# Routing's token loop in the joint pass of a graph transformer layer, with a reordered fifth and sixth group and a three-part projection

## The chip, the cores and the metric

The kernel runs on one core of a Trainium2 chip. The metric is the device time of one launch in microseconds (us). The core has five engines with a queue each: TensorE (PE, its weight loads shown as PEld), VectorE (DVE), ScalarE (ACT), GpSimd (POOL) and SyncE (SP). Every queue runs in order; a wait on a semaphore holds up all that stands behind it on the same queue. SP issues the plain transfers, POOL the indirect gathers.

## The reference

The input is x of 3125 tokens of 768 values and a graph of 53,125 edges (25,000 edges in both directions and a loop at each token, sorted by destination). Cut to what matters:

```python
xn = layernorm(x)
def gat(x, W, a_src, a_dst, bias, concat):          # two layers: 4 heads of 512, then 1 head of 768
    h = (x @ W).reshape(N, H, C)
    e = leaky_relu((h * a_src).sum(-1)[src] + (h * a_dst).sum(-1)[dst], 0.2)
    ex = exp(e - segment_max(e, dst)[dst])
    alpha = ex / (segment_sum(ex, dst)[dst] + 1e-16)
    return segment_sum(h[src] * alpha, dst) + bias
gnn = gat(elu(gat(xn, W1, ..., b1)), W2, ..., b2)
# attention with random features: 12 heads of 64, 256 features a head
q, k, v = split(xn @ w_qkv.T)
qp = exp(dash(q) - diag(q) - max(dash(q), -1)) + eps      # dash: product with proj_mat
kp = exp(dash(k) - diag(k) - max(dash(k))) + eps
att = (qp @ (kp.T @ v)) / (qp @ kp.sum(0))
x = x + gnn + att @ w_proj.T + b_proj
# 8 experts, the two best of each token
xn2 = layernorm(x);  logits = xn2 @ Wr + br
gates, chosen = top2(softmax(logits));  gates /= gates.sum()
y = sum over the chosen of gate * (gelu(xn2 @ W1[e] + b1[e]) @ W2[e] + b2[e])
out = x + layernorm(y) * ln_g + ln_b
```

## The kernel before, in words

Tokens are worked on in 25 tiles of 128 (the last has 53). The phases follow one another with a barrier between: `phase_q` (first layernorm, key side of the attention), the first graph layer, `phase_f` and `phase_g` (the two products of the graph layers; `phase_g` stores the rows of the second layer's table `tab2`, each with its two edge logits), the joint pass `mix_out` (lines 2051 to 2570, tiles with the prefix m_), `phase_route` (r_), `phase_experts` (e_, 56 tiles of 128 gathered tokens, each of one expert) and `phase_combine` (o_ and z_).

**The joint pass** does two things in one loop over tiles. The attention's query side goes through six groups of two heads: dashes (PE, line 177), maximum (DVE, 2283), exponential (ACT, 2224), turn of the features (PE, 2480), spread, which is the copy out of PSUM with eps added (ACT at 2231 for even groups, DVE at 2296 for odd ones), product with the context (PE, 2492), division (DVE, 2310 and 2316), turn of the result (PE, 2506) and projection (PE, 2518: 12 f32 matmuls for each half of 384 columns), then the residual (DVE, 2303). Dashes, maxima and exponentials run one whole tile ahead. The second graph layer takes 20 gathers of 128 rows of `tab2` a tile (POOL, 2193) into a ring of 36 row slots, forms the edge logits (DVE, 2352 to 2381), their maximum (2385), a turn of it (PE, 2525), shift and exponential, and the edge sums (PE, 2538). Five steps of edge sums stand per tile, and each frees four slots of the ring. In the code of before the edge logits stand in group 3 counted from 0 and the maxima in group 4. The end of a tile is the result (DVE, 2423), which adds the graph layer's part to x, and a store of x as `x2` by SP. POOL adds both layers' biases to x (2199 once, 2205 for each tile) in front of each tile's gathers. `QueryAhead` holds the buffers that are loaded before the pass begins.

**The order** is written out by hand: each engine has a loop over tiles and groups, and semaphores tie them. PE's order within a group is edge sums (group 0), dashes, turns, the product of the group before, turns of the attention (2 and 3), turn of the edge maxima (4), projection halves (4 and 5), edge sums (1 to 3).

**Routing** (2573 to 2897) then loops over the tiles: load of `x2`, moments (DVE, 186 to 189), the reciprocal root of the variance in two steps (POOL, 195 and 197), normalization (DVE, 2725), store of it as `xn2`, six turns (PE, 2851), copies (ACT), narrow products and the logits (PE, 2868). In the same loop the 16 tiles of the experts' second weight come in and are split into a high part (ACT) and a low part (DVE); the loads of the first weight and the constants follow. After the loop a chain, mostly of DVE, finds the two best experts of every token, their places and the lists that the experts gather by (2766 to 2838); one-hot tiles are made by DVE (2620) and, ten of them, by POOL (2677). `phase_experts` (2900) gathers its tokens by POOL (2957) and beside that adds ln_b to x (25 loads, POOL adds and stores as `xs`). `phase_combine` (3108) gathers two expert rows for each token (3151) and loads `xs`, six tiles of which (`REST`) came in during the last expert tiles.

The product in three parts (`product3`, line 138) splits both factors into fp32r high and low parts and adds high x high, high x low and low x high.

Of the kernel before, what the change touches and what calls it, by code (L numbers as in the profile page):

```python
# [47 lines left out]
REST = 6  # L48
# [1623 lines left out]
class QueryAhead:  # L1672
# [5 lines left out]
    def __init__(self, nc, io, dram, keep, s):  # L1678
# [3 lines left out]
        self.ctx, self.diag = s.sb("ctx", [P, CTXW]), s.sb("diag", [P, NT * HEADS])  # L1682
# [28 lines left out]
def phase_g(nc, io, dram, keep, ahead):  # L1711

    NK = HID // P
    with Pool(nc, "g") as s:
# [5 lines left out]
        junk = s.sb("junk", [P, D])  # L1720
        prod = [s.bank(f"prod{i}") for i in range(2)]
        a_in, in_sem, out_sem = s.sem("a_in"), s.sem2("in"), s.sem2("out")
        ones_set, hi_done, lo_done, prod_full, row_done, dot_done = (s.sem(n) for n in (
            "ones_set", "hi_done", "lo_done", "prod_full", "row_done", "dot_done"))
# [8 lines left out]
        def _(sp):  # L1733
# [6 lines left out]
            def load(p, b, first, last):  # L1740
# [59 lines left out]
        def _(dve):  # L1800
# [12 lines left out]
            dve.wait_ge(ones_set, 2)  # L1813

            def step(p, b, first, last):
# [29 lines left out]
def aggregate_general(nc, io, dram, keep, layer):  # L1845
# [10 lines left out]
    with Pool(nc, f"x{layer}") as s:  # L1856
# [9 lines left out]
        res, bias = s.sb("res", [TW, D]), s.sb("bias", [TW, D])  # L1866
# [30 lines left out]
        def _(sp):  # L1897
            with sp.If(too_long(sp)):
                sp.dma_start(ids[:, :], io["node_ids"].partition_broadcast(P)).then_inc(const_in, 16)
                sp.dma_start(pick[:, :], io["head_pick"]).then_inc(const_in, 16)  # L1900
                sp.dma_start(bias[:, :], io["b2"].partition_broadcast(TW)).then_inc(const_in, 16)
# [45 lines left out]
        def _(dve):  # L1947
            with dve.If(too_long(dve)):
                dve.wait_ge(const_in, 48)
# [4 lines left out]
                def before(T):  # L1954
# [11 lines left out]
                    if layer == 2:  # L1966
                        dve.tensor_tensor(res[:, :], res[:, :], bias[:, :], ALU.add).then_inc(state_step, 1)
                    else:
                        dve.sem_inc(state_step, 1)
# [81 lines left out]
def mix_out(nc, io, dram, keep, ahead):  # L2051
# [7 lines left out]
    RING = 36  # L2059
# [4 lines left out]
    with Pool(nc, "m" if merged else "c") as s:  # L2064
        held = ahead if merged else QueryAhead(nc, io, dram, keep, s)
        pj_h, pj_l, ctx, diag, w, qt_l = held.pj_h, held.pj_l, held.ctx, held.diag, held.w, held.qt_l
        qt_h = s.sb2("qt_h", [P, KC, P], F32R)
        qp, qpt = s.sb("qp", [P, HEADS * M]), s.sb2("qpt", [P, 4 * P])
        mx, nb, rdn = s.sb("mx", [P, 2]), s.sb2("nb", [P, HEADS]), s.sb("rdn", [P, HEADS])
        att, at = s.sb2("att", [P, D]), s.sb("at", [P, KC, P])  # L2070
        x = [s.sb(f"x{i}", [P, D]) for i in range(XR)]
        bias, eps = s.sb("bias", [P, D]), s.sb("eps", [P, 1])
        dash, turn = [s.bank(f"dash{i}") for i in range(2)], s.bank("turn")
        num, pj = s.bank("num"), s.bank("pj")
        bias_in = s.sem("bias_in")
# [3 lines left out]
        (eps_set, bias_done, xb_done, dash_full, mx_done, nb_done, exp_done, turn_full, qpa_done, qpd_done, num_full, rdn_done,  # L2079
         att_done, atr_full, at_done, proj_full, res_done) = (s.sem(n) for n in (  # L2080
# [129 lines left out]
        def _(act):  # L2210
            with act.If(mine(act)):
# [39 lines left out]
                for g in range(6):  # L2251
                    exps(0, g)
# [1068 lines left out]
```

## Time and profile before

| | |
|---|---|
| time, median of 3 runs | 3520.78 us (3520.33 to 3523.48) |
| the profiled execution's own time | 3530.35 us |
| its span, first to last instruction | 3528.7 us, mean granted clock of PE 0.930 |
| PE busy | 3074.5 us (87%) |
| DVE busy | 1911.5 us (54%) |
| POOL busy | 1537.3 us (44%) |
| ACT busy | 1131.4 us (32%) |
| DMA | 755.62 MB, mean 214 GB/s |

A busy share is an average over stages with different limits, so the profile is read stage by stage: for each stretch of the span the busy time of each engine with its count of instructions, the granted clock of PE (1.00 is 2.4 GHz, 0.50 is 1.2 GHz), the share in which the DMA engines were busy and what they moved. A row of the timeline is an instruction or a run of like ones: start, length, engine, line, output and inputs, shapes, count, and in brackets the idle time before it with what ended that.

### The profile page before, as it was taken

What the parts mean: (1) busy time and instruction counts of PE and PEld (TensorE: products, weight loads), DVE (VectorE), ACT (ScalarE), POOL (GpSimd) and SP (SyncE); (2) the same over time, 40 slices, a digit from 0 to 9 for tenths busy, and PEclk for the clock granted to TensorE, in tenths of its full rate; (3) what the DMA queues carried; (4) which work ended last, traced back from release to release, by engine and by line L of the source; (5) the groups of instructions that cost most, each with busy time, mean ns of one, the idle gap of its engine ahead of it and who ended that gap; (6) DMA issues with size and microseconds to landing.
All of it is one profiled execution on the core that took longest, in us unless ns stands there. A gap on an engine that the chain in (4) does not pass through costs nothing. (4 is left out here: it accounts for less than half of the span.)

```text
span 3528.7 us, 62778 instructions
## 1 busy us (share of the span) xinstructions
PE 3074.5 (87%) x21762; PEld 2515.1 (71%) x21763; DVE 1911.5 (54%) x4456; ACT 1131.4 (32%) x2421; POOL 1537.3 (44%) x1512
## 2 busy tenths in 40 slices
PE   7985999999999699999799996799999996689930
PEld 6974777777777488899799996566666663489930
DVE  4854666666666454444422222566666664633357
ACT  2323444444344243333412212233333322323321
POOL 1335777777777200000000002777777771333346
PEclk9997999999999799999899997899999997589975
DMA  5746888888888464544565664888888874657777
GB/s 185 233 162 227 269 266 275 270 272 267 274 270 269 130 188 130 141 131 138 170 123 85 88 90 130 290 288 289 290 286 291 288 228 132 222 188 240 242 242 268
DMA packets 276408, 755.62 MB, mean 214 GB/s; under 512 B 86635, under 2 KB 99646, under 8 KB 272902
## 3 DMA queue, kind: packets, MB, share of 16 engines
q1 hardware_dynamic: 178886, 366.15, 35.3%
q0 software_dynamic: 97216, 385.59, 34.1%
q8 instruction: 168, 2.75, 0.3%
q14 instruction: 138, 1.13, 0.1%
HBM read 676.48 MB, written 167.42 MB: 239 GB/s over the span
## 5 line engine op out<-in xcount | busy, mean ns | idle before, releaser
L939 POOL DMA_INDIRECT k_rows<-tab,k_pick x576 | 583.9, 1014 | 227.6 <-issue 162.9
L2193 POOL DMA_INDIRECT m_rows<-tab,a_e x460 | 477.9, 1039 | 148.7 <-issue 137.5
L1394 PE MATMUL k_num<-k_rows,k_wt 128*32 128x384 f32 (+1 forms) x3200 | 283.1, 494 | 15.1 <-ACT k_wt L1034 15.1
L144 PE MATMUL g_prod<-g_w_hi,g_h_h 128*128 128x384 f32 x768 | 258.6, 337 | 10.1 <-DVE g_h_l L1804 10.1
L145 PE MATMUL g_prod<-g_w_lo,g_h_h 128*128 128x384 f32 x768 | 258.2, 336 | 0.0
L146 PE MATMUL g_prod<-g_w_hi,g_h_l 128*128 128x384 f32 x768 | 258.1, 336 | 0.0
L1656 PE MATMUL f_prod<-f_a_h,f_w_hi 128*128 128x512 f32 (+1 forms) x672 | 253.6, 377 | 2.2 <-DVE f_w_lo L1599 2.2
L1658 PE MATMUL f_prod<-f_a_h,f_w_lo 128*128 128x512 f32 (+1 forms) x672 | 246.4, 367 | 0.0
L1657 PE MATMUL f_prod<-f_a_l,f_w_hi 128*128 128x512 f32 (+1 forms) x672 | 246.3, 366 | 0.0
L1768 POOL MEMSET g_row<- 128x1 f32 x2 | 0.1, 100 | 542.3 <-issue 542.3
L2518 PE MATMUL m_pj<-a_w,m_at 128*128 128x384 f32 x600 | 208.4, 498 | 7.8 <-DVE m_x L2303 7.8
L1592 DVE TENSOR_TENSOR f_a_l<-f_turn,f_a_h 128x512 fp32r<-128x512 f32 (+1 forms) x168 | 98.9, 629 | 211.5 <-ACT f_a_h L1559 211.4
L144 PE MATMUL k_gemm<-k_w_hi,k_xt_h 128*128 128x384 f32 x576 | 202.1, 351 | 0.0
L1394 PEld LDWEIGHTS k_num<-k_rows,k_wt 128*32 128x32 f32 x3200 | 94.3, 110 | 146.9 <-issue 122.5
L2173 POOL MEMSET m_eps<- 128x1 f32 x1 | 0.1, 98 | 454.9 <-issue 454.9
L146 PE MATMUL k_gemm<-k_w_hi,k_xt_l 128*128 128x384 f32 x576 | 193.8, 336 | 0.0
L145 PE MATMUL k_gemm<-k_w_lo,k_xt_h 128*128 128x384 f32 x576 | 193.2, 335 | 0.0
L1008 ACT ACTIVATE k_kp<-k_dash,k_nr 128x256 f32<-128x256 f32 x300 | 117.8, 476 | 221.8 <-DVE k_nr L1103 218.6
L2538 PE MATMUL m_out<-m_rows,m_wt 128*32 128x384 f32 x2000 | 183.2, 493 | 0.0
L2224 ACT ACTIVATE m_qp<-m_dash,m_nb 128x256 f32<-128x256 f32 x300 | 125.6, 471 | 159.2 <-PE m_turn L2480 92.1
L2518 PEld LDWEIGHTS m_pj<-a_w,m_at 128*128 128x128 f32 x600 | 113.3, 196 | 81.9 <-DVE m_x L2303 13.0
L2283 DVE TENSOR_REDUCE m_mx<-m_dash 128x2 f32<-128x512 f32 x150 | 103.2, 688 | 102.2 <-PE m_dash L177 99.1
(377 smaller groups left out, 7648.8 us busy)
## 6 DMA issues: line engine op xcount, KB each, us to landing
agg<-k_outb SPq DMA_DIRECT2D x100, 384.0 KB
f_a_in<-agg SPq DMA_DIRECT2D x100, 384.0 KB, 7.4
g_h<-h SPq DMA_DIRECT2D x25, 1024.0 KB, 11.9
ys<-e_y SPq DMA_DIRECT2D x56, 384.0 KB, 3.3
h<-f_e SPq DMA_DIRECT2D x16, 1024.0 KB, 5.2
tab<-q_xn SPq DMA_DIRECT2D x25, 388.5 KB, 5.5
tab<-g_row SPq DMA_DIRECT2D x25, 385.5 KB, 4.6
m_own<-tab SPq DMA_DIRECT2D x25, 385.5 KB, 7.7
```

The costliest lines, as they stand in the source:

```text
L144: pe.matmul(out, x_hi[k], w_hi[k], start=(k == 0), stop=False)
L145: pe.matmul(out, x_hi[k], w_lo[k], start=False, stop=False)
L146: mm = pe.matmul(out, x_lo[k], w_hi[k], start=False, stop=(last and k == n - 1))
L939: pool.indirect_dma_start(rows[:, place(u, n), :], None, dram["tab1"], at, bounds_check=bound, oob_is_err=False).then_inc(rows_in[i], 16)
L1394: mm = pe.matmul(num[i][o, 0:n], wt[u % 2][:, v, o], rows[:, place(u, 2 * (half + v) + g), a:a + n], start=(v == 0), stop=(v == 1), tile_p ...
L1656: pe.matmul(prod[c][:, 0:n], w_hi[:, k, o], a_h[b][:, k, 0:n], start=(k == 0), stop=False)
L1657: pe.matmul(prod[c][:, 0:n], w_hi[:, k, o], a_l[b][:, k, 0:n], start=False, stop=False)
L1658: mm = pe.matmul(prod[c][:, 0:n], w_lo[:, k, o], a_h[b][:, k, 0:n], start=False, stop=(k == KC - 1))
L2193: pool.indirect_dma_start(rows[:, place(h, c) + k, :], None, tab, at, bounds_check=bound, oob_is_err=False).then_inc(rows_in[h % 2], 16)
L2224: act.activation(qp[:, a * M:(a + 1) * M], dash[g % 2][:, (a % 2) * M:(a % 2 + 1) * M], ACT.Exp, bias=nb[t % 2][:, a:a + 1]).then_inc(exp_ ...
L2518: mm = pe.matmul(pj[:, 0:384], at[:, k, :], w[:, k, 384 * c:384 * c + 384], start=(k == 0), stop=(k == KC - 1))
L2538: mm = pe.matmul(out_b[i][k * TW:(k + 1) * TW, 0:n], wt[h % 2][:, c, k, :], rows[:, place(h, c) + k, a:a + n], start=(c == 0), stop=(c == ...
```

## The change

- **`phase_g`**: `b2` and `b_proj` are loaded as broadcasts ahead of the second tile's input and added once; each row of `tab2` gets their sum after its two logits (DVE), and its store waits for that. POOL's bias adds of the joint pass go.
- **Joint pass, attention**: dashes, maxima and exponentials run two groups ahead instead of a tile (`later`); the feature buffer `qp` holds four heads' features instead of twelve heads', other buffers of pairs are single. All six spreads are ACT's. The projection weight is split in two at the start, one k a group of tile 0 (high on ACT, low on DVE), the attention is split as well (`att_high` on ACT, `att_low` on DVE), and the projection is `product3`.
- **Joint pass, edges**: edge logits in group 4 counted from 0 (the fifth), maxima in group 5 (the sixth); the first two edge sums stand behind the turns of group 0. The ring has 32 rows, the last four of which lie in the memory of the projection weight, so the gathers of tile 1 that go there wait for the split.
- **Joint pass, routing**: the token loop's steps go in: moments of tile t-1 at the end of iteration t, normalization and the shift by ln_b of tile t-2 in group 3, its turns and copies in group 5, its narrow products and logits in groups 0 and 1 of the next iteration, and the two steps of the reciprocal root behind tile t's gathers on POOL. The pass stores `xn2` and `xs` instead of `x2`; its loop is longer by two iterations.
- **`phase_route`**: the token loop is kept under a condition for graphs that the joint pass does not take. Constants and weights are loaded from the start; ten of the 16 low parts of the second weight are POOL's, in front of its one-hot tiles, the other six come last on DVE.
- **`phase_experts` and `phase_combine`**: the shift pass of x goes; `REST` is 9 instead of 6.

The diff, cut to its core:

```diff
@@ phase_g
+ sp.dma_start(last_b[:, :], io["b2"].partition_broadcast(P)).then_inc(bias_in, 16)
+ sp.dma_start(junk[:, :], io["bproj"].partition_broadcast(P)).then_inc(bias_in, 16)
...
- sp.wait_ge(dot_done, t * 2 + 2)
+ sp.wait_ge(rowb_done, t + 1)
...
+ dve.wait_ge(dot_done, t * 2 + 2)
+ dve.tensor_tensor(row[b][:, 0:D], row[b][:, 0:D], last_b[:, :], ALU.add).then_inc(rowb_done, 1)
@@ mix_out
- RING = 36
+ RING = 32
...
+ def later(t, g):
+     return divmod(6 * t + g + 2, 6)
...
- pool.wait_ge(x_in[t % XR], 16 * (t // XR + 1))
- pool.tensor_tensor(x[t % XR][:, :], x[t % XR][:, :], bias[:, :], ALU.add).then_inc(xb_done, 1)
- if merged and t >= 1:
-     gathers(t)
+ gathers(t)
+ if t >= 2:
+     layernorm_rstd(pool, mv, vps, rstd, ..., t - 2)
@@ mix_out, DVE
+ if 1 <= t <= NT and g == 2:
+     att_low(t - 1, 0)
+ if 1 <= t <= NT and g == 5:
+     residual(t - 1, 0)
+ td, gd = later(t, g)
+ if td < NT:
+     maxima(td, gd)
+ if merged and t >= 3 and g == 1:
+     logits_out(t - 3)
  if t < NT and g in (2, 4):
      divide(t, g // 2 - 1)
...
+ if merged and 2 <= t < NT + 2 and g == 3:
+     normed(t - 2)
+     shifted(t - 2)
- if merged and t < NT and g == 3:
+ if merged and t < NT and g == 4:
      edge_logits(t)
- if merged and t < NT and g == 4:
+ if merged and t < NT and g == 5:
      edge_maxima(t)
...
+ moments(t - 1)
@@ mix_out, PE
- for k in range(KC):
-     mm = pe.matmul(pj[:, 0:384], at[:, k, :], w[:, k, 384 * c:384 * c + 384], start=(k == 0), stop=(k == KC - 1))
+ product3(pe, pj[:, 0:384], [at_h[:, k, :] for k in ks], [at_l[:, k, :] for k in ks],
+          [w_h[:, k, o] for k in ks], [w_l[:, k, o] for k in ks]).then_inc(proj_full, 1)
...
+ if merged and t >= 3 and g == 0:
+     route_parts(t - 3)
+ if merged and t >= 3 and g == 1:
+     route_logits(t - 3)
...
+ if merged and 2 <= t < NT + 2 and g == 5:
+     norm_turns(t - 2)
@@ phase_route
+ with sp.If(general(sp)):
+     ...
+ for n in range(LOWS):
+     pool.wait_ge(hi_done, n + 1)
+     pool.tensor_tensor(w2_l[:, c, e * D:(e + 1) * D], stage[n % S][:, :], o.bitcast(F32), ALU.subtract).then_inc(lo_done, 1)
...
+ for n in range(LOWS, len(JOBS)):
+     down_low(n)
@@ phase_experts
- pool.tensor_tensor(xs[t % SR][:, :], xs[t % SR][:, :], shift[:, :], ALU.add).then_inc(xs_done, 1)
```

## Rows read from the trace of the kernel before

**Rows 1.** Table of stages: stretch, busy us (instructions) of each engine, PEclk, DMA share, GB/s.

```profile
core 0: us, PE busy (x) PEld busy (x) DVE busy (x) ACT busy (x) POOL busy (x), PEclk, DMA share, GB/s
...
2250.00:2920.00 670.00, 627.51 (x5025) 409.52 (x5024) 446.21 (x1029) 209.13 (x449) 510.12 (x475) 1.00 0.83 277
...
2960.50:3061.00 100.50, 73.90 (x500) 53.51 (x500) 60.18 (x117) 43.80 (x91) 28.04 (x55) 0.52 0.85 271
3061.00:3096.50 35.50, 9.19 (x58) 7.08 (x58) 27.82 (x62) 3.48 (x3) 16.70 (x10) 0.53 0.21 87
...
3116.00:3389.00 273.00, 269.53 (x1741) 265.18 (x1739) 103.27 (x218) 88.11 (x218) 91.20 (x74) 1.00 0.68 231
3389.00:3529.00 140.00, 0.00 (x0) 0.00 (x0) 103.60 (x150) 23.37 (x25) 100.47 (x100) 0.51 0.81 270
```

**Rows 2.** Instructions of line 2423 and its timeline near the joint pass's end.

```profile
L2423 DVE SCALAR_TENSOR_TENSOR m_x<-m_acc,m_rden,m_x x25: 1017/1018/1070, 2259.0 to 2946.3; 128x768 f32<-128x768 f32 x25
...
2899.70 1.02 DVE L2423 SCALAR_TENSOR_TENSOR m_x<-m_acc,m_rden,m_x 128x768 f32<-128x768 f32 x1
```

**Rows 3.** Groups of instructions (busy us, mean ns | idle us, releaser), 2446 to 2731.

```profile
L2193 POOL DMA_INDIRECT m_rows<-tab,a_e x197 | 205.3, 1042 | 63.5 <-issue 59.3 <-PE m_out L2538 4.2
```

**Rows 4.** Timeline of POOL at the joint pass's start.

```profile
2207.77 3.56 POOL L2205 TENSOR_TENSOR m_x<-m_x,m_bias 128x768 f32<-128x768 f32 x2
```

**Rows 5.** Timeline of DVE in the middle of the joint pass.

```profile
2504.76 0.69 DVE L2296 TENSOR_SCALAR m_qpt<-m_turn 128x512 f32<-128x512 f32 x1 [0.92 <-PE m_turn L2480]
...
2505.36 0.82 DVE L2352 TENSOR_TENSOR m_wt<-m_rel,m_ramp 128x640 f32<-128x640 f32 x1
...
2509.04 1.25 DVE L2385 TENSOR_REDUCE m_zmax<-m_wt 128x128 f32<-128x640 f32 x1
```

**Rows 6.** Timeline of PE in the middle of the joint pass.

```profile
2504.06 0.66 PE L2480 MATMUL m_turn<-keep_ident,m_qp 128*128 128x128 f32 x4
2504.55 1.00 PE L2492 MATMUL m_num<-a_ctx,m_qpt 128*128 128x65 f32 x8
2505.40 0.50 PE L2506 MATMUL m_pj<-keep_ident,m_att 128*128 128x128 f32 x3
...
2510.34 0.33 PE L2525 MATMUL m_zbank<-keep_ident,m_zmax 128*128 128x128 f32 x1 [0.68 <-DVE m_zmax L2385]
2510.51 4.04 PE L2518 MATMUL m_pj<-a_w,m_at 128*128 128x384 f32 x12
```

**Rows 7.** Timeline of DVE in the chain behind routing's loop.

```profile
3060.78 0.37 DVE L2766 TENSOR_TENSOR r_lg<-r_logit_b,r_br 128x200 f32<-128x200 f32 x1 [6.33 <-PE r_logit_b L2868]
...
3093.96 0.22 DVE L2838 CAST w_list<-r_list_b 128x56 int32<-128x56 f32 x1 [0.78 <-PE r_list_b L2897]
```

**Rows 8.** Instructions of line 2957 and the landing of their transfers.

```profile
L2957 POOL DMA_INDIRECT e_x<-xn,w_list x56: 942/950/1157, 3096.5 to 3358.7; - x56
...
DMA to landing us min/median/max: 3.6/4.7/6.9
```

**Rows 9.** Instructions of line 2677 (duration ns min/median/max, first and last start).

```profile
L2677 POOL TENSOR_SCALAR r_xt<-r_iota,r_row x10: 596/642/3774, 3074.8 to 3090.9; 128x128 bf16<-128x128 f32 x10
```

**Rows 10.** Table of stages: phase g.

```profile
1718.00:2163.70 445.70, 423.03 (x2400) 422.11 (x2400) 126.69 (x232) 101.43 (x182) 0.13 (x2) 0.97 0.61 106
```

**Rows 11.** Groups of instructions in routing's loop, 2960.5 to 3061.

```profile
L186 DVE BATCH_NORM_STATS2 r_st<-r_x 128x6 f32<-128x384 f32 x50 | 25.4, 550 | 28.5 <-DMA r_x<-x 28.0
...
L2725 DVE TENSOR_SCALAR r_xn<-r_x,r_mv,r_rstd 128x768 f32<-128x768 f32 x25 | 16.8, 673 | 0.7 <-POOL r_rstd L197 0.7
...
L197 POOL TENSOR_TENSOR r_rstd<-r_vps,keep_minus_half 128x1 f32<-128x1 f32 x25 | 13.7, 549 | 2.0
```

**Rows 12.** Timeline of DVE at the joint pass's start.

```profile
2212.37 0.83 DVE L2372 SCALAR_TENSOR_TENSOR m_wt<-m_wt,m_rows 128x640 f32<-128x640 f32 x1 [7.08 <-DMA m_rows<-tab,a_e]
```

**Rows 13.** Timeline of ACT at the start of phase g's second tile.

```profile
1745.81 1.33 ACT L1777 ACTIVATE g_h_h<-g_h,keep_minus_one 128x512 fp32r<-128x512 f32 x2 [3.93 <-DMA g_h<-h]
```

**Rows 14.** Waits (who, for whom: us, times, longest), 3389 to 3529.

```profile
ACT o_y L3167 <- DMA o_g<-ys,w_pos: 95.7, 24, 10.0
```

More of the change, by code:

```diff
@@ L47 @@
 HC = DHID // 2
-REST = 6
+REST = 9
 ETILES = (2 * N + NEXP * (P - 1)) // P
@@ L1965, in before @@
                     dve.tensor_copy(acc[:, :], own[:, 0:D + 1]).then_inc(state_step, 1)
[L1966 to L1969, printed above, removed]
+                    dve.sem_inc(state_step, 1)
                     dve.wait_ge(state_step, T * JS + JS)
@@ L2109, in mine, with row, source_logits @@
             return longest <= CAP if merged else longest > CAP
+        def later(t, g):
+            return divmod(6 * t + g + 2, 6)
+        def row(r):
+            return rows[:, r, :] if r < OWN else extra[:, r - OWN, :]
+        def source_logits(r, n):
+            where = rows[:, r:r + n, D + 1:D + 2] if r < OWN else extra[:, :, D + 1:D + 2]
+            return where.rearrange("p (c k) a -> p c k a", k=GR)
         def place(h, c):
@@ L2187, in gathers @@
                             pool.sem_inc(gather_go, 1)
+                        if h == 1 and place(h, c) == OWN:
+                            pool.wait_ge(wl_done, KC)
                         for k in range(GR):
@@ L2230, in spread_even, with weight_high, att_high @@
                         act.wait_ge(num_full, 6 * t + g - 1)
[L2231 to L2233 removed]
+                    act.activation(qpt[g % 2][:, :], turn[:, :], ACT.Identity, bias=eps[:, 0:1]).then_inc(qpt_done, 1)
+                def weight_high(k):
+                    act.wait_ge(w_in, 16 * KC)
+                    act.activation(w_h[:, k, :], w[:, k, :], ACT.Copy).then_inc(wh_done, 1)
+                def att_high(t, i):
                     if t and i == 0:
@@ L2538, in edge_sums, with norm_turns @@
                             mm = pe.matmul(out_b[i][k * TW:(k + 1) * TW, 0:n], wt[h % 2][:, c, k, :],
-                                           rows[:, place(h, c) + k, a:a + n], start=(c == 0), stop=(c == SLOTS - 1),
+                                           row(place(h, c) + k)[:, a:a + n], start=(c == 0), stop=(c == SLOTS - 1),
                                            tile_position=(0, k * TW), skip_group_check=True)
                     mm.then_inc(slot_done, 1)
+                def norm_turns(u):
+                    pe.wait_ge(xn_done, u + 1)
+                    pe.wait_ge(acc_done, 2 * min(u + 2, NT))
+                    for i in range(2):
+                        for j in range(3):
+                            k = 3 * i + j
+                            mm = pe.transpose(out_b[i][:, j * P:(j + 1) * P], xn[:, k * P:(k + 1) * P], keep["ident"][:, :])
+                        mm.then_inc(xn_turned, 1)
@@ new lines, in route_parts @@
+                def route_parts(u):
+                    if u == 0:
+                        pe.wait_ge(wr_in, 32)
+                    else:
+                        pe.wait_ge(log_done, u)
+                    pe.wait_ge(xt_done, 2 * u + 2)
+                    pe.wait_ge(res_done, 2 * min(u + 2, NT))
+                    for k in range(KC):
+                        q = k % 4
+                        mm = pe.matmul(pj[32 * q:32 * q + 32, 0:P], wr[:, k, :], own[(u + 1) % 2][:, k * P:(k + 1) * P], start=(k < 4),
+                                       stop=(k + 4 >= KC), tile_position=(0, 32 * q), skip_group_check=True)
+                    mm.then_inc(part_full, 1)
@@ new lines, in _ @@
+            for dst_, src_ in ((br, "br"), (ramp, "expert_ramp"), (iota, "row_ids")):
+                sp.dma_start(dst_[:, :], io[src_].partition_broadcast(P)).then_inc(c_in, 16)
+            for dst_, src_ in ((ids, "token_ids"), (tri, "below"), (ones, "all_ones"), (folds, "folds")):
+                sp.dma_start(dst_[:, :], io[src_]).then_inc(c_in, 16)
+            sp.dma_start(moe["b1"][:, :], io["eb1"].partition_broadcast(P)).then_inc(c_in, 16)
+            for n in range(S):
+                load_down(n)
```

589 lines of the change are left out of this document (310 added, 279 removed).

## The prediction

> **What bounds the kernel now.** I read the table of stages first [rows 1]. The joint pass (second graph layer plus query side of the attention) keeps PE busy for 627.5 of 670 us at full granted clock. The routing stage has its token loop from 2960.5 to 3061 with the clock granted at half (0.52), then a short chain to 3096.5. The expert stage is PE's own (269.5 of 273 us), the combination at the end has no PE at all.
>
> Next the period of the joint pass. The result of a tile comes at 2259.0 first and at 2899.7 for the last but two [rows 2]: 640.7 / 22 = 29.1 us a tile. Three engines stand close to that. PE: 0.937 x 29.1 = 27.25 us of work. POOL: 20 gathers a tile at 1.042 us with 0.32 us of idle time before each (63.5 / 197) are 27.2 us [rows 3], the bias add is 1.8 more (two took 3.56, [rows 4]), so 29.0; its waits for a free ring slot come to 4.2 us in about ten tiles (the same row). POOL is thus as full as PE, though no share of busy time says so: 0.32 us before each gather looks idle and is not to be had. DVE (446 of 670 us) has room, but its order matters: the edge logits are one block from 2505.36 to 2510.29 [rows 5], and PE's turn of their maxima waits 0.68 us for it [rows 6].
>
> **Routing's loop.** It goes from its own stage (100.5 us) into the joint pass. What is left in the routing stage is the chain that starts with the logits' sum at 3060.78 and ends with the list at 3093.96 [rows 7], 33.2 us, and 2.5 us to the first expert gather at 3096.5 [rows 8]: 35.7 us. But the loop had hidden the loads of the expert weights, which now stand alone: w1 4.7 MB, w2 4.8 MB, b1 0.8 MB, 10.3 MB in all; at the 271 GB/s of the old loop [rows 1] that is 38 us from the stage's first issue. The chain can start when eight constants and the b1 broadcast are in, about 7.5 us in by my count of nine issues and a landing; without any collision the first gather comes at 7.5 + 35.7 = 43 us, and not before the last of w2 is split, 38 + 3 + some 5 = 46 us. Ten of the low halves move to POOL at about 1.8 us each, 18 us, ahead of POOL's ten one-hot tiles on the same queue. Those tiles took 0.6 us alone and up to 3.77 us beside DVE's long instructions [rows 9]. If the low halves stretch as much, POOL ends its ten lows near 45 us, then ten tiles at 0.6 and 5 us of list and barrier follow: 56 us; if DVE's chain has to wait for them as well, six of them add 6 x 1 to that, 62. I take 51 us, between the ends 46 and 62, nearer to the first because half of the lows run beside DVE's short instructions and not beside the long ones. Before, this stretch was 3096.5 - 2960.5 = 136.0 us. **Routing: -85.0 us (-90 to -74).** One more branch around an unused loop: +1.2 (0.3 to 3.5), an estimate from the 14 us between the last result at 2946.3 and 2960.5, in which two such phases are skipped.
>
> A rule bears on this. The Trainium skill ("SBUF — State Buffer", Who interferes with whom) says that a DVE instruction with two SBUF inputs and a GpSimd instruction that reads SBUF exclude one another, the second to start waiting for the whole of the first. The stretched one-hot tiles agree. Taken at its word for all ten lows it gives the 62 us; without it 46.
>
> **The joint pass, tile by tile.** PE: the projection is 12 f32 matmuls of 384 columns a half, 4.04 us for half a tile with its tail, about 3.9 from start to start [rows 6]; in three fp32r parts it is 18 matmuls a half. Phase g runs just that form, 2,400 matmuls in 423.0 us [rows 10], 176 ns each, so 3.2 us a half: -1.5 us a tile. Added: six turns of xn, about 0.65 (three such turns take 0.5 with their tail), six narrow products and the logits, 0.6. PE's work goes from 27.25 to 27.0 us.
>
> POOL loses the 1.8 us add and gets the two steps of rstd, 0.55 each by the old loop [rows 11] and 0.35 of gaps, 1.45: 27.2 + 1.45 = 28.65. The normalization on DVE (0.67 us, [rows 11]) may keep POOL from writing a gather meanwhile; nothing in the joint pass before shows that pair, so 0 to 0.7, and I take 0.25, as most DVE instructions left the gathers at 1.0. POOL: 28.9 us a tile.
>
> DVE loses three spreads (0.69 each) and gets the moments (2 x 0.55 + 0.2), the normalization 0.67, the shift about 0.95, two low halves of the attention 1.1 and the logits' copy 0.15: +2.1 us, to about 21.5 of 29. Its order is the point: the edge logits now stand in the fifth group behind the second division. PE reaches its turn after a half projection 3.2, a turn 0.66 and a heads product 1.0 [rows 6], 4.9 at most, while DVE needs 0.6 + 4.93 us [rows 5]: PE waits 0.8 to 1.4 instead of 0.68, and the second half of the projection waits behind the residual, which is behind the logits, 0.3 to 0.6. The wait of a second turn for the first spread goes, since the edge sums now stand between. So PE gives 27.0 + 1.4 to 2.6 = 28.4 to 29.6.
>
> ACT takes all six spreads and the copies of xn: 31% busy before, some 45% after, with nothing late by itself. The 32 ring rows free a slot one group later and the logits are read one group later; the two cancel as long as eight gathers after the first edge sum (last issue 12.4 us into the tile) land by 19 us. The expert gathers land in 3.6 to 6.9 us [rows 8], so 2 us are spare. DMA gets 0.39 MB more a tile, on some 8 MB (277 GB/s for 29.1 us), at a share of 0.83 [rows 1].
>
> The longest of these is POOL's 28.9, and I take it: 23 tiles x -0.2 = **-4.6 us**; ends 28.0 (POOL's two steps at no cost, PE's waits at 1) and 30.4 (each of three new orders costs half a microsecond more): -25 to +30.
>
> **The ends of the joint pass.** Start: tile 1's gathers no longer stand behind three POOL adds of 1.8 us [rows 4], but 12 of them wait for the split projection weights, which are done only after the first edge logits; these started at 2212.37 [rows 12]. -1.5 (-5 to +2). End: the last tile's moments, rstd, normalization, turns, two copies, products, logits and copy follow one another, 1.3 + 1.3 + 0.7 + 0.7 + 1.0 + 0.8 + 1.0 = 6.8, less 1.5 of projection and part of the store that runs beside it: +4.9 (+3 to +7).
>
> **Phase g.** Two broadcasts of 384 KB stand ahead of tile 1's input on SP's queue, and ACT already waits 3.93 us for that input [rows 13]: 0.79 MB at the joint pass's 277 GB/s [rows 1], +2.8. The added sum of the row is hidden under PE in all tiles but the last, +1.0. Together +3.8 (+1 to +4.8). Behind SP's wait for that sum stands only the next load of h.
>
> **Experts** are PE's; the shift they lose lay on POOL and SP: 0 (-1 to 0). **Combination**: ACT waits 95.7 us for the gathers [rows 14] with DMA at 0.81 to the end [rows 1]; three of its loads of 384 KB move into the experts' tail, 1.18 MB at the stage's 270 GB/s, 4.4 at most; as the experts' last transfers share the queue I take -3.9 (-4.4 to -2).
>
> **Sum** against the profiled execution's 3530.35 us (span 3528.7): -85.0 + 1.2 - 4.6 - 1.5 + 4.9 + 3.8 - 3.9 = -85.1, so 3445.3. That execution is 9.6 us above the median of the runs, 3520.78; the same difference on the median gives 3435.7, forecast 3436.
>
> **Rivals.** (a) The joint pass slows: the fifth group becomes the place where PE waits (logits behind the division, residual behind logits, rstd behind 20 gathers) and the period is 30.4: 23 x 1.5 = +34.5, 3470. For it speaks that four engines are within 10% of the period; against it that each new wait is short by the rows. (b) It quickens to 28.0, if rstd hides in POOL's slot waits: -20.7, 3415. For: POOL's slot waits were not zero. (c) Slower than before: the last two chunks of a tile are issued only after its predecessor's first edge sums, and if they land over 11 us after issue, DVE's logits, PE and the next release all wait, one for one; 13 us would make it 32.6 + 2 = 34.6 us a tile and 3567. The start-up comes nearest (7 us of DVE idle, [rows 12]), so this is far off. (d) The change does not act: the routing stage keeps its loop for the general case. The merged pass ran (its tiles carry its prefix in all rows), so the condition is false and the loop is skipped; were it not, the time would be some 80 us above the forecast's, no gain.
>
> **Chances.** Forecast 3408 to 3450: 0.55; (a) 3450 to 3500: 0.25; (b) below 3408: 0.13; (c) 0.04; (d) 0.01; between 3500 and the old time 0.02. Range 3405 to 3478. About 0.2% (7 us) is what a measurement of this kernel can tell from no change; faster 0.95, same 0.01, slower 0.04.
>
> **What would show it.** In the changed trace: the distance of two results in the joint pass (28.9), POOL's gathers without idle time beyond 0.3 us, PE's wait before the turn of the maxima (about 1.2), no routing loop, 51 us from the first constant to the first expert gather, and POOL's low halves near 1.8 us. Wrong would make it a rows wait on DVE in front of the logits, or a DVE wait for rstd.

## The result and the profile after

The changed kernel takes 3501.37 us (median of 4 runs, 3498.63 to 3504.62) against 3522.13 us before (4 runs): a ratio of 0.9936, 95% interval 0.9924 to 0.9947. The change makes it 21 us faster where 85 were forecast. The profiled execution has 3498.99 us and a span of 3497.3, 31.4 us shorter than the span of before; the terms below add up to these 31.4. Some 10 of them are no gain of the change: the profiled execution of before took 3530.35 us, more than any of those four runs (at most 3526.05). Which of the terms hold these 10 us is not shown.

The table of stages of the changed kernel, with the columns of [rows 1]: the joint pass, and routing from its first transfer up to the first expert gather.

```profile
core 0: us, PE busy (x) PEld busy (x) DVE busy (x) ACT busy (x) POOL busy (x), PEclk, DMA share, GB/s
2250.00:2920.00 670.00, 625.82 (x5488) 488.04 (x5489) 466.77 (x1110) 262.91 (x565) 498.76 (x479) 0.94 0.86 285
...
3002.60:3067.00 64.40, 9.19 (x58) 7.09 (x58) 48.01 (x68) 16.70 (x19) 37.99 (x21) 0.50 0.52 165
```

Routing's 136.0 us have become 64.4, at half clock as before. In the joint pass PE has as much busy time as before in 670 us, but at a granted clock of 0.94 instead of 1.00. The results of the tiles, the line that answers to [rows 2]:

```profile
L2487 DVE SCALAR_TENSOR_TENSOR m_x<-m_acc,m_rden,m_x x25: 1007/1008/1032, 2256.2 to 2980.7; 128x768 f32<-128x768 f32 x25
```

From the first result to the last it is 724.5 us; before it was 687.3. So the joint pass lost 37.2 us. Counted as in the prediction, from the first result to the last but two, a tile takes 30.8 us ((2932.95 - 2256.19) / 22) instead of 29.1; the mean of all 24 intervals, which the runs below are compared by, is 30.2, as the last of them is short. Where a tile loses its time shows the same table for three tiles, from result to result, and for three stretches of 2 us within another:

```profile
2345.40:2378.20 32.80, 30.04 (x256) 23.66 (x254) 21.38 (x51) 12.09 (x26) 23.92 (x23) 0.90 0.83 274
2378.20:2407.20 29.00, 27.33 (x258) 21.10 (x256) 21.53 (x53) 12.09 (x26) 20.89 (x21) 1.00 0.84 283
2407.20:2438.00 30.80, 28.66 (x256) 22.33 (x254) 21.53 (x52) 12.10 (x26) 24.32 (x24) 0.94 0.87 297
2336.00:2338.00 2.00, 0.38 (x3) 0.14 (x1) 1.97 (x3) 0.02 (x1) 1.70 (x2) 1.00 1.03 396
2338.00:2340.00 2.00, 1.86 (x7) 1.78 (x7) 1.90 (x7) 0.84 (x2) 1.64 (x2) 0.59 0.92 331
2340.00:2342.00 2.00, 2.00 (x9) 2.00 (x8) 0.96 (x4) 0.00 (x0) 1.44 (x2) 0.56 0.84 296
```

A tile of the middle takes 29.0 us at clock 1.00, some 30.7 at 0.94 and some 32.8 at 0.90. In the stretches: at 2336 PE works for 0.38 us of 2, and then the clock is granted at 0.59 and 0.56 for 4 us. Of the 24 intervals between results the clock stayed at 1.00 in three of the middle and in the first and last. The waits of twenty tiles (2284 to 2904; who waits for whom, us, times, longest):

```profile
DVE m_wt L2467 <- PE m_zbank L2631: 45.8, 20, 3.5
...
DVE a_w L2503 <- POOL m_rstd L197: 40.8, 20, 3.1
PE m_zbank L2627 <- DVE m_zmax L2449: 40.5, 20, 2.9
POOL m_rows L2230 <- PE m_out L2642: 28.2, 17, 3.0
```

PE waits 2.0 us a tile at the turn of the edge maxima (before 0.68, [rows 6]), DVE 2.0 us for the reciprocal root, POOL up to 3.0 us for a ring slot. POOL's gathers into the ring in that stretch, as in [rows 3]:

```profile
L2230 POOL DMA_INDIRECT m_rows<-tab,a_e x354 | 393.5, 1112 | 135.4 <-issue 107.2 <-PE m_out L2642 28.2
```

POOL's own work, its busy time and the gaps that no wait explains, is 29.2 us a tile ((461.3 + 122.5) / 20 for all its instructions from 2284.10 to 2904.07), and its waits for a slot add 1.7 ((28.2 + 6.3) / 20, the 6.3 for the four rows in the weight's memory).

One tile in the timeline of the changed kernel, first POOL's:

```profile
2317.98 1.00 POOL L2230 DMA_INDIRECT a_w<-tab,a_e  x1 [1.28 <-PE m_out L2642]
...
2328.85 0.21 POOL L195 TENSOR_TENSOR m_vps<-m_mv,keep_ln_eps 128x1 f32<-128x1 f32 x1
2329.14 0.56 POOL L197 TENSOR_TENSOR m_rstd<-m_vps,keep_minus_half 128x1 f32<-128x1 f32 x1
...
2348.54 1.01 POOL L2230 DMA_INDIRECT m_rows<-tab,a_e  x1 [1.28 <-PE m_out L2642]
```

The same stretch in DVE's timeline:

```profile
2329.73 0.68 DVE L2503 TENSOR_SCALAR a_w<-m_x,m_mv,m_rstd 128x768 f32<-128x768 f32 x1 [1.78 <-POOL m_rstd L197]
...
2332.68 0.81 DVE L2417 TENSOR_TENSOR m_wt<-m_rel,m_ramp 128x640 f32<-128x640 f32 x1
...
2336.47 1.23 DVE L2449 TENSOR_REDUCE m_zmax<-m_wt 128x128 f32<-128x640 f32 x1
```

And in PE's:

```profile
2335.13 1.00 PE L2592 MATMUL m_num<-a_ctx,m_qpt 128*128 128x65 f32 x8
2337.75 0.33 PE L2627 MATMUL m_zbank<-keep_ident,m_zmax 128*128 128x128 f32 x1 [1.62 <-DVE m_zmax L2449]
...
2343.01 0.27 PE L2631 MATMUL m_zbank<-keep_ident,m_m 128*128 128x128 f32 x1
...
2346.20 2.79 PE L2642 MATMUL m_out<-m_rows,m_wt 128*32 128x384 f32 x32
```

Read as one chain it closes on itself. The slot that POOL waits for is freed at 2317.98; eight gathers and the two steps of the root follow to 2329.70; DVE, idle for 1.78 us, normalizes, shifts, takes a maximum, divides, and ends the edge logits' maximum at 2337.70; PE, idle for 1.62 us, turns it and does half a projection, mostly at half clock; the turn that spreads the maxima (L2631) is at 2343.01, 5.3 us after the first, the first edge sums from 2346.20, and the next slot is free at 2348.54: 30.56 us, the period.

In routing, DVE's timeline:

```profile
3012.99 0.37 DVE L2902 TENSOR_TENSOR r_lg<-late_per_tile,r_br 128x200 f32<-128x200 f32 x1 [23.86 <-DMA w_b<-in_eb]
...
3015.39 1.89 DVE L2910 SCALAR_TENSOR_TENSOR r_rest<-r_hot,r_lg 128x200 f32<-128x200 f32 x1
...
3021.10 0.36 DVE L2907 TENSOR_REDUCE r_best<-r_eq 128x25 f32<-128x200 f32 x1
3021.50 1.45 DVE L2908 TENSOR_TENSOR r_hot<-r_eq,r_best 128x200 f32<-128x200 f32 x1
```

And the instructions of POOL's two lines there (duration in ns, least, median and longest; first and last start):

```profile
L2819 POOL TENSOR_TENSOR w_w_l<-r_stage,w_w_h x10: 1804/1818/1935, 3015.2 to 3039.8; 97x768 fp32r<-97x768 f32 x10
...
L2823 POOL TENSOR_SCALAR r_spots<-r_iota,r_row x10: 594/2062/3547, 3041.6 to 3059.5; 128x128 bf16<-128x128 f32 x10
```

The chain starts 10.4 us after the stage's first transfer, behind the broadcast of b1. Instructions that took 0.37 us before POOL's low halves began (3015.2) take 1.45 to 1.89 beside them, and POOL's one-hot tiles take up to 3.55 beside DVE's long instructions, as in [rows 9]. The last of ACT's high halves, which waits for its load:

```profile
3044.51 0.84 ACT L2843 ACTIVATE w_w_h<-r_stage 97x768 fp32r<-97x768 f32 x1 [0.90 <-DMA r_stage<-in_eb]
```

Behind it on ACT's queue stand two copies of one-hot columns that DVE's chain needs, and from it to the first gather at 3067.0 it is 22.5 us.

### The profile page after: what moved, and what is told of

Same layout as the page of the kernel before. It is cut to its first block and busy times, and to the rows that moved or that the text cites. A ratio compares the mean times of both kernels' runs of the same rounds, so it can differ in the third digit from the quotient of the medians.

```text
span 3497.3 us, 63516 instructions
## 1 busy us (share of the span) xinstructions
PE 3035.9 (87%) x22062; PEld 2575.9 (74%) x22063; DVE 1946.6 (56%) x4516; ACT 1175.4 (34%) x2502; POOL 1490.2 (43%) x1472
## 5 line engine op out<-in xcount | busy, mean ns | idle before, releaser
L2230 POOL DMA_INDIRECT m_rows<-tab,a_e x404 | 446.2, 1104 | 152.9 <-issue 121.7
L2267 ACT ACTIVATE m_qpt<-m_turn,m_eps 128x512 f32<-128x512 f32 x150 | 103.5, 690 | 181.9 <-PE m_turn L2580 181.9
L2642 PE MATMUL m_out<-m_rows,m_wt 128*32 128x385 f32 (+1 forms) x1760 | 161.2, 492 | 0.6 <-ACT m_wt L2287 0.6
L144 PEld LDWEIGHTS g_prod<-g_w_hi,g_h_h 128*128 128x128 f32 x768 | 145.9, 190 | 13.5 <-ACT g_row L1798 8.1
L2592 PE MATMUL m_num<-a_ctx,m_qpt 128*128 128x65 f32 x1200 | 155.7, 274 | 0.0
```

The costliest lines, as they stand in the source:

```text
L144: pe.matmul(out, x_hi[k], w_hi[k], start=(k == 0), stop=False)
L2230: pool.indirect_dma_start(row(place(h, c) + k), None, tab, at, bounds_check=bound, oob_is_err=False).then_inc(rows_in[h % 2], 16)
L2592: mm = pe.matmul(num[:, c:c + VW], qpt[g % 2][:, (2 * a + m) * P:(2 * a + m + 1) * P], ctx[:, (2 * h + m) * VW:(2 * h + m + 1) * VW], star ...
L2642: mm = pe.matmul(out_b[i][k * TW:(k + 1) * TW, 0:n], wt[h % 2][:, c, k, :], row(place(h, c) + k)[:, a:a + n], start=(c == 0), stop=(c == S ...
```

## The experiments

Each is an edit of the changed kernel. Ratios are to the kernel before.

**The root's two steps earlier on POOL.**

```diff
  for c in range(SLOTS):
+     if merged and h >= 2 and c == 3:
+         layernorm_rstd(pool, mv, vps, rstd, ..., h - 2)
...
- if t >= 2:
-     layernorm_rstd(pool, mv, vps, rstd, ..., t - 2)
```

> Changed kernel with POOL's two rstd steps of tile t-2 put in front of the fourth chunk of tile t's gathers, where POOL waits 1.3 to 3.4 us for a ring slot, instead of behind the twentieth gather. Theory A (the joint pass is held by a loop of waits in which DVE's normalization waits 2.0 us a tile for rstd, the edge logits come late by that and PE idles at the turn of the maxima): DVE's wait for rstd goes to 0, PE's wait falls from 2.1 to about 1.3 us, the granted clock stays up in most tiles, period 30.7 to about 29.3, time 3501 to 3470. Theory B (the loop goes through ring slot, eight gathers and their landing, and rstd lies in its shadow): DVE then waits for the landing instead, period 30.4 to 30.7, time 3493 to 3501.

3552.73 us, 0.73% slower than before (ratio 1.0073, 1.0051 to 1.0096); neither theory had that. Its waits in the same stretch, 2284 to 2904:

```profile
POOL m_vps L195 <- DVE m_mv L2494: 86.8, 19, 6.7
...
PE m_zbank L2625 <- DVE m_zmax L2447: 66.3, 18, 6.8
...
DVE m_wt L2434 <- DMA m_rows<-tab,a_e: 40.6, 17, 5.5
```

POOL now waits 4.6 us a tile (86.8 / 19) for the moments, which DVE makes at the end of an iteration, and eight gathers are queued behind that wait. They land late, so the logits wait for them, and PE waits 3.7 us. The interval between results grew to 32.1 us ((3024.2 - 2253.2) / 24, from 30.2). The run refutes the place and leaves theories A and B as they were; it shows that what delays those eight gathers delays the period.

**Normalization and shift later on DVE.**

```diff
- if merged and 2 <= t < NT + 2 and g == 3:
-     normed(t - 2)
-     shifted(t - 2)
...
      sums(t - 1)
+ if merged and 2 <= t < NT + 2 and g == 5:
+     normed(t - 2)
+     shifted(t - 2)
```

> Changed kernel with DVE's normalization and shift moved from the fourth group to the sixth, between the edge maxima's sums and the edge shift, where DVE idles 2.3 us a tile for PE; POOL's order is as in the changed kernel. Theory A (these two steps and their wait for rstd stand in front of the edge logits): the logits start up to 2.7 us earlier, as far as the gathers have landed, PE's wait at the turn of the maxima falls below 1 us, the clock stays at 1.00, period 29.0, time 3462. Theory B (the landing of the last gathers sets the logits): the logits gain 0.5 us or less, period 30.2 to 30.7, time 3490 to 3501. Slower if the normalization now delays the edge shift.

3497.21 us (ratio 0.9916, 0.9900 to 0.9933); first to last result 716.2 us, 8.3 less than the changed kernel. Its waits, 2284 to 2904:

```profile
DVE m_mx L2344 <- PE m_dash L177: 46.3, 20, 2.3
...
PE m_zbank L2627 <- DVE m_zmax L2449: 36.0, 20, 2.9
...
DVE m_wt L2436 <- DMA m_rows<-tab,a_e: 11.7, 17, 1.7
```

What left the path in front of the logits was not gained: DVE now waits 2.3 us for PE's dashes and 0.7 us for the gathers, and PE still waits 1.8. The time is in the range of theory B. Theory A falls as the main cause; the wait for the root was in the shadow of other arms of the same loop.

**PE kept at work while it waits.**

```diff
  def edge_turn(h):
+     if h:
+         for i in range(16):
+             pe.transpose(zbank[:, 2 * P:3 * P], keep["ident"][:, :], keep["ident"][:, :])
      pe.wait_ge(zmax_done, h + 1)
```

> Changed kernel with 16 turns of the identity added on PE in front of the turn of the edge maxima, about 1.75 us of PE work a tile whose result is not used; they fall into PE's idle time there (2.1 us a tile). Theory C (the idle time costs little by itself, but the granted clock falls behind it and the half projection and the turns behind it run at half speed): the clock stays at 1.00, the period falls to 29.0 to 29.3 although PE has more to do, time 3501 to 3465. If the clock is only a symptom and the loop of waits alone sets the period: 30.7, time 3501; if PE's own work counts: up to 32, 3530.

3473.68 us (ratio 0.9853, 0.9837 to 0.9869). Its table of stages and its results:

```profile
2250.00:2920.00 670.00, 659.08 (x6097) 515.18 (x6096) 488.63 (x1155) 274.88 (x591) 520.08 (x501) 1.00 0.86 292
...
L2487 DVE SCALAR_TENSOR_TENSOR m_x<-m_acc,m_rden,m_x x25: 1007/1007/1020, 2256.6 to 2950.8; 128x768 f32<-128x768 f32 x25
```

The clock is 1.00 in the whole stretch, and first to last result is 694.2 us instead of 724.5, though PE does more. 30 of the 37 us lost in the joint pass come from the clock that falls behind PE's wait. POOL's gathers, 2284 to 2904:

```profile
L2230 POOL DMA_INDIRECT m_rows<-tab,a_e x369 | 409.5, 1110 | 118.9 <-issue 114.2 <-PE m_out L2645 4.8
```

POOL's own work is again 29.2 us a tile ((482.0 + 131.0) / 21), while its waits for a slot went from 1.7 to 0.2: with the clock up, a tile of the middle takes 29.5 us ((2904.49 - 2284.62) / 21), and POOL is nearly the bound that the prediction took it for, with the ring of 32 rows unchanged.

**POOL's low halves taken out of routing.**

```diff
- pool.tensor_tensor(w2_l[:, c, e * D:(e + 1) * D], stage[n % S][:, :], o.bitcast(F32), ALU.subtract).then_inc(lo_done, 1)
...
+ act.activation(w2_l[:, c, e * D:(e + 1) * D], stage[n % S][:, :], ACT.Copy, scale=0.0).then_inc(lo_done, 1)
```

> Changed kernel in which POOL's ten low halves of the experts' second weight are left out (ACT writes zeros in their place, so the experts' outputs lack those parts). Theory D (POOL's low halves and DVE's short instructions hold one another up, about 1.4 us for each of ten DVE instructions): the DVE chain in routing runs without stretched instructions, first expert gather about 52 us after the stage's first constant instead of 64, time 3501 to 3489. If the loads or the one-hot tiles set the end instead: 62 to 64 us, time within 3 us of 3501.

3501.53 us (ratio 0.9927, 0.9910 to 0.9943); 62.5 us from the first constant to the first gather instead of 64.4. DVE's timeline in routing:

```profile
3015.87 0.37 DVE L2913 SCALAR_TENSOR_TENSOR r_rest<-r_hot,r_lg 128x200 f32<-128x200 f32 x1
...
3027.92 3.56 DVE L2960 TENSOR_TENSOR r_cols<-r_iota,r_col 128x1600 bf16<-128x1600 f32 x2
3046.59 3.56 DVE L2964 TENSOR_TENSOR r_cols<-r_cols,r_iota 128x1600 bf16<-128x1600 bf16 x2 [15.10 <-ACT r_cols L2856]
```

By its numbers the second expectation holds (62 to 64 us, 3501). Half of theory D shows all the same: DVE's instruction that took 1.89 us takes 0.37, and the column instructions start at 3027.92, 14 us earlier against the chain's start than in the changed kernel (3041.65 there). But then DVE waits 15.1 us for ACT, whose two column copies are queued behind the high halves of weights that are still landing. ACT's zeros, which the edit puts on the same queue, are not the reason: the copies start 41.4 us after the first transfer here (3044.94 - 3003.5) and 42.7 in the changed kernel (3045.26 - 3002.6). Two paths of like length end there. Taking one away shows 2 us in the stage and none in the time (3501.53 against 3501.37).

**A smaller ring.**

```diff
- RING = 32
+ RING = 28
...
- OWN = RING - GR
+ OWN = RING
```

> Changed kernel with a ring of 28 rows instead of 32 (the memory lent by the projection weight is not used for gathers). Theory E (the period is a closed loop: the first edge sums free a slot, the remaining gathers of the tile follow, land, and the edge logits, the turn, the spread and the next first edge sums stand behind them): twelve gathers instead of eight lie in the loop, four more at 1.41 us each, so the period is 30.7 + 4 to 5.6, about 35 to 36.5, time 3600 to 3640. If the ring is not in the loop (POOL's or PE's work sets the period): 30.7, time 3501.

3617.49 us in its one run. Its results and POOL's waits for a slot, 2284 to 2904:

```profile
L2487 DVE SCALAR_TENSOR_TENSOR m_x<-m_acc,m_rden,m_x x25: 1007/1009/1017, 2259.3 to 3100.7; 128x768 f32<-128x768 f32 x25
...
POOL m_rows L2230 <- PE m_out L2642: 122.9, 17, 8.0
```

(3100.7 - 2259.3) / 24 = 35.1 us an interval, against 30.2: 4.9 us more for four gathers more in the loop, and POOL waits 7.2 us a tile for its slot (122.9 / 17). That is what theory E expected. The mean clock of the pass fell as well, from 0.94 to 0.88, so the 4.9 us are not the gathers alone.

**The projection in f32.**

```diff
- product3(pe, pj[:, 0:384], [at_h[:, k, :] for k in ks], [at_l[:, k, :] for k in ks],
-          [w_h[:, k, o] for k in ks], [w_l[:, k, o] for k in ks]).then_inc(proj_full, 1)
+ for k in range(KC):
+     mm = pe.matmul(pj[:, 0:384], at_h[:, k, :], w_h[:, k, 384 * c:384 * c + 384], start=(k == 0), stop=(k == KC - 1))
+ mm.then_inc(proj_full, 1)
```

> Changed kernel with the projection done as before in f32, 12 matmuls a half instead of 18 (no split of the weight or of the attention; the copy of the weight stands in its place). Theory C with E (the faster projection only brings PE earlier to the turn of the maxima, where it idles and the granted clock falls): PE has 1.5 us more work a tile, its wait there falls from 2.1 to about 1.3 us, the clock falls in fewer tiles, period 29.3 to 30.2, time 3470 to 3490. If PE's own work sets the period: 32.2 us, time 3536. If the projection does not matter: 3501.

3486.23 us (ratio 0.9884, 0.9867 to 0.9900). Its table of stages and its results:

```profile
2250.00:2920.00 670.00, 644.85 (x5264) 429.76 (x5263) 454.32 (x1077) 264.98 (x568) 487.36 (x482) 0.98 0.85 286
...
L2475 DVE SCALAR_TENSOR_TENSOR m_x<-m_acc,m_rden,m_x x25: 1007/1008/1073, 2253.9 to 2970.5; 128x768 f32<-128x768 f32 x25
```

With a slower projection on PE the pass is 7.9 us faster (716.6), at a clock of 0.98: PE's wait fell from 2.0 to 1.1 us a tile and the clock fell in seven of the 24 intervals instead of 19. The profiled execution, 3495.51 us, is the slowest of the four, so its 7.9 us are less than the 15 between the medians. The edit also takes two low halves of 0.56 us a tile off DVE, and the run does not part that from the slower projection.

**The same with four ring rows more.** The edit is `RING = 36` on top of the one above.

> As the run before it, with a ring of 36 rows, which the memory of the low halves gives room for. Theory E: only four gathers stand behind the freed slot instead of eight, POOL waits for no slot, the gathers land some 5 us earlier in the tile, and the period falls to what POOL or PE need, 29.0 to 29.4; time 3465 to 3475. If the ring is not in the loop: as the run before it.

3467.90 us (ratio 0.9829, 0.9813 to 0.9846). Its table of stages, its results and PE's wait, 2284 to 2904:

```profile
2250.00:2920.00 670.00, 658.30 (x5487) 441.46 (x5487) 472.37 (x1114) 273.42 (x592) 503.03 (x499) 1.00 0.86 292
...
L2475 DVE SCALAR_TENSOR_TENSOR m_x<-m_acc,m_rden,m_x x25: 1007/1008/1061, 2256.0 to 2946.4; 128x768 f32<-128x768 f32 x25
...
PE m_zbank L2609 <- DVE m_zmax L2437: 8.3, 21, 0.5
```

PE's wait is 0.4 us, the clock 1.00 throughout, and 690.4 us from first to last result: four rows are worth 26 us between these two traces and 18 between the medians. Nearly all of it is the clock: the tiles of the run before that stayed at 1.00 took 29.2 to 30.0 us, those that did not 32.0 to 34.3, and here a tile takes 29.2 to 29.4. PE is busy for 658 of 670 us and is the bound.

**Routing in another order.** DVE's `down_low` calls are spread as the expectation says (not shown).

```diff
- S, PAD, WT, CH, LOWS = 6, 16, 64, 10, 10
+ S, PAD, WT, CH, LOWS = 6, 16, 64, 10, 4
...
- sp.dma_start(moe["b1"][:, :], ...).then_inc(c_in, 16)
+ sp.dma_start(moe["b1"][:, :], ...).then_inc(w_in, 16)
...
- for n in range(S, len(JOBS)):
+ for n in range(S, 2 * S):
      down_high(n)
  for i in range(2):
      act.wait_ge(same_done, i + 1)
      ...
+ for n in range(2 * S, len(JOBS)):
+     down_high(n)
```

> Changed kernel with routing's stage in another order: POOL makes four of the 16 low halves instead of ten, DVE twelve (two after the gates, six behind the first one-hot columns, four at the end), ACT's two column copies stand in front of its last four high halves, and the chain no longer waits for the broadcast of b1. Theory D (two paths of like length: DVE held up by POOL's low halves, and ACT's column copies queued behind the high halves of weights that still land): first expert gather about 56 to 59 us after the first constant instead of 64, time 3501 to 3495. If the loads alone set the end: 63 to 64 us, 3501.

3491.35 us (ratio 0.9897, 0.9881 to 0.9914). Its first transfer of routing and its expert gathers, with their first and last start:

```profile
L2793 SPq DMA_DIRECT2D r_br<-in_br x1: 342/342/342, 3003.0 to 3003.0; - x1
...
L3069 POOL DMA_INDIRECT e_x<-xn,w_list x56: 944/944/1131, 3060.9 to 3320.5; - x56
```

57.9 us from the first constant to the first gather. In eight kernels of this study with the stage's order unchanged, the changed kernel among them, it was 64.0 to 70.1, in the four with this order 55.5 to 57.9, so the gain of 6 us and more is no chance. The chain starts 7.0 us after the first transfer (3009.95) instead of 10.4. The edit changes three things at once, and what each is worth is not shown.

**The first edge sums where they stood before.**

```diff
  for g in range(6):
+     if merged and 1 <= t <= NT and g == 0:
+         edge_sums(t - 1, 0)
+         edge_sums(t - 1, 1)
...
- if merged and 1 <= t <= NT and g == 0:
-     edge_sums(t - 1, 0)
-     edge_sums(t - 1, 1)
```

> Changed kernel with PE's first two edge sums of a tile in front of the dashes and turns of group 0, where they stood before the change. Theory E (closed loop from the freed slot to the next freed slot, 30.7 us): the slot is freed about 1.2 us earlier, less some 0.7 us in which PE now waits for the edge exponentials, so the period falls by 0.5 to 1.2 us, time 3501 to 3473 to 3490. If PE's new idle time brings the granted clock down once more a tile: period 31.5 to 32.3, time 3520 to 3540.

3491.52 us (ratio 0.9908, 0.9885 to 0.9931). Its table of stages and its results:

```profile
2250.00:2920.00 670.00, 622.08 (x5553) 477.15 (x5551) 480.45 (x1131) 263.01 (x575) 489.06 (x486) 0.98 0.85 287
...
L2487 DVE SCALAR_TENSOR_TENSOR m_x<-m_acc,m_rden,m_x x25: 1007/1008/1018, 2254.3 to 2967.2; 128x768 f32<-128x768 f32 x25
```

712.9 us, 11.6 less, 0.5 us a tile, the low end of what theory E gave. But the clock rose with it, and a tile at 1.00 is no shorter than the changed kernel's 29.0: it takes 29.5 to 29.8 us, one at 0.95 some 31.2. What fell is PE's wait at the turn of the maxima, to 1.1 us (22.3 / 20), and with it the number of intervals below 1.00, nine instead of 19. That the earlier slot by itself shortens the period is not shown.

**Combinations.**

> The 16 turns of the identity on PE and routing's other order together. Theories C and D add up, as they lie in stages that follow one another: -28 and -10 us against the changed kernel's 3501, so about 3463; if routing's gain was chance (its stage varied from 62 to 70 us between runs of kernels that leave it alone): 3474.

> The projection in f32 with 36 ring rows, and routing's other order. Against the run without the latter (3468): -6 to -12, so 3456 to 3462; period 29.25 and clock 1.00 as there, PE busy 98% of the joint pass. If routing's gain was chance: 3468.

> The changed kernel with the first edge sums ahead, the 16 turns of the identity, DVE's normalization late and routing's other order. If each shortens the loop by itself (theory E with C): period below 29.4, down to the 28.9 of POOL's own work, and time 3445 to 3458. If the order of the first edge sums costs PE time or clock: 29.4 to 30.5 and 3463 to 3490.

The first takes 3460.34 us (ratio 0.9822, 0.9797 to 0.9847), close to the sum of its parts. The second takes 3453.50 (0.9806, 0.9784 to 0.9828), a little under what was expected, and is faster than both kernels, by 1.9% and by 1.3% (0.9806 / 0.9936 = 0.9869); its joint pass:

```profile
2250.00:2920.00 670.00, 657.92 (x5484) 440.98 (x5485) 471.54 (x1113) 272.05 (x589) 499.65 (x495) 1.00 0.86 290
```

The third gained nothing over the identity turns alone: with 3473.49 us (0.9862, 0.9841 to 0.9883) it lies in the second of its two ranges. Its table of stages, its results and PE's wait in front of the edge sums, 2284 to 2904:

```profile
2250.00:2920.00 670.00, 644.36 (x5961) 499.16 (x5959) 479.77 (x1136) 264.99 (x573) 495.05 (x489) 1.00 0.87 288
...
L2487 DVE SCALAR_TENSOR_TENSOR m_x<-m_acc,m_rden,m_x x25: 1006/1008/1018, 2253.6 to 2962.9; 128x768 f32<-128x768 f32 x25
...
PE m_out L2645 <- ACT m_wt L2287: 15.5, 20, 0.8
```

Its clock is at 1.00 and yet an interval is 29.6 us on the mean (709.3 / 24), above the 28.9 of the identity turns alone (694.2 / 24). PE's 0.8 us a tile before the edge sums, for their exponentials, are part of it; the rest stays open. A tile of the middle takes some 30.1 us, and POOL waits 1.6 us a tile for its slots ((27.8 + 5.1) / 20): in this order the loop costs time without the clock.

## Why the prediction was wrong, point by point

**The joint pass** (forecast -4.6, measured +37.2) carried the error. PE's and POOL's work were near enough: POOL's own 28.9 us are 29.2, and a tile in which the clock stays up takes 29.0 us. In POOL's sum two errors partly made up for one another: the step on L195 takes 0.20 us instead of 0.55, while a gather takes 1.11 us on the mean instead of 1.04, 1.4 us a tile where 0.25 stood. Two steps failed.

The first: "The 32 ring rows free a slot one group later and the logits are read one group later; the two cancel as long as eight gathers after the first edge sum (last issue 12.4 us into the tile) land by 19 us." The gathers do land in time (DVE waited 3.8 us for them in 20 tiles). But I checked one deadline, not the whole way round from a freed slot to the next. The chain above, which closes in 30.56 us, and the ring of 28 rows (+4.9 us an interval) show that this loop holds the period; the ring of 36 (-26 us with the f32 projection) and the earlier edge sums (-11.6 us) fit it, but there the clock rose too. At full clock, in the changed kernel's order, the loop of 32 rows costs little: with it the identity turns bring back 30 of the 37 us.

The second: "PE waits 0.8 to 1.4 instead of 0.68". It was 2.0. DVE's wait for the root, which I had named as a sign of error, is not the reason: with the normalization elsewhere PE still waits 1.8, as DVE's maximum in front of the logits waits for PE's own dashes. PE's quicker projection is probably much of it: with the f32 one, and DVE lighter by 1.1 us, PE waits 1.1. What the wait would do to the clock was in no term: the table of before shows 1.00 throughout, and I took that as given. The identity turns show the price, 30 us. That is the larger of the two errors.

Rival (a) had nearly the outcome (30.4 us a tile, here 30.8) by "the fifth group becomes the place where PE waits", at 0.25; its mechanism was half there, since it priced the waits as time alone and had no clock in it. Its range ended at 3500, so the measured 3501 fell into the gap that had 0.02. Rival (c) had the ring, with a landing as the point from which it decides, and that was not the point.

**Three parts instead of f32** gives PE its 1.5 us a tile, as forecast from [rows 10]: PE's work is 28.7 us a tile with the f32 projection and 36 rows (603.4 / 21, 2284.24 to 2898.75) and 27.3 in the changed kernel's tile at 1.00. But the gain went into the wait, and from there into the clock.

**Routing** (-85.0 with ends of -90 and -74, measured 136.0 - 64.4 = -71.6): the term was mis-sized, 51 against 64.4 us. Two paths end there almost together. On DVE's, the chain started 10.4 us in instead of 7.5, because the broadcast of b1 is the last of the eight constants. Of the two ends I leaned to the lower, "because half of the lows run beside DVE's short instructions"; but the short instructions were stretched four- and fivefold as well. By the rule of the Trainium skill ("SBUF — State Buffer", Who interferes with whom), a DVE instruction with two SBUF inputs contends with a GpSimd instruction that reads SBUF, and one with a single input, outside the modes that use both ports, does not. The trace agrees: those of DVE with two SBUF inputs took 1.45 to 1.89 us beside POOL's subtraction, while the reductions between them, with one input, kept their 0.36. On the other path, the last high half starts 41.9 us in, near the 38 of the loads, but what follows it takes 22.5 us and not the 3 + 5 of the lower end. What neither end had is ACT's column copies behind the high halves: without POOL's low halves it is still 62.5, so the upper end of 62 came near with only one of the two paths in it, which is luck.

**Start and phase g** (+2.3, measured -4.2): phase g took 4.6 us more from its first instruction to that of the joint pass (forecast 3.8). From there the first result comes after 76.8 us instead of 85.6, -8.8 against -1.5. I priced POOL and the weights there and left out that the changed pass begins with two groups of maxima and exponentials ahead where the old one did all six; that this is the reason follows from the order and was not tested.

**End and branch** (+6.1): 21.9 us from the last result to routing's first transfer instead of 14.2, +7.7. **Experts and combination** (-3.9): from the first expert gather to the end 430.3 us instead of 432.2, -1.9.

The sum: 1.4 (the earlier phases of this execution) + 4.6 - 8.8 + 37.2 + 7.7 - 71.6 - 1.9 = -31.4 us.

## What to carry to other kernels

When a buffer ring gets smaller, walk the whole way from a freed slot round to the next freed slot and add up everything in it on all engines; a period that fits every engine's work can still be exceeded by that loop. Price a new wait of PE twice, once as time and once as the clock it may cost for the work behind it, and ask whether quicker work ahead of the wait only makes it longer. When work moves from DVE to POOL to shorten a chain on DVE, count both as one queue for the instructions that hold each other up, and look whether another path, here the loads, ends as late.

## What was not expected of the hardware

The clock fell, in 19 of 24 intervals, behind single waits of PE of 1.2 to 2.9 us inside a stage that kept PE busy for 93% of its time, and was near half for about 4 us in the tile shown; in three tiles of the middle, waits of 1.5 to 1.7 us left it at 1.00, and in the kernel before so did waits of 0.6 to 0.7 us at the same place. Sixteen turns without use, 1.75 us of work a tile, made the kernel some 28 us faster (3473.68 against 3501.37). POOL's addition on one column, 0.55 us in routing's loop, took 0.2 us in the joint pass. A gather's issue on POOL took 0.99 to 1.02 us where it began with DVE idle (2284 to 2900), but 1.35 to 1.38 in all 20 cases where it began within DVE's normalization (L2503, 128x768) and 1.35 to 1.73 in all 20 where it began within DVE's subtraction of two 128x768 tiles (L2337). No run tests that pair by itself.
